# Expert results scattered to token-pair rows, 126- and 128-row score contractions, and the second FFN's routing one iteration later

### Which function is being tuned?

```python
def _L0_ffn_ref(x, router_w, w1, v1, w2, bias):
    xt = x.reshape(B * S, d)
    scores = jax.nn.softmax(xt @ router_w, axis=-1)
    expert_weights, expert_idx = jax.lax.top_k(scores, TOP_K)
    h = gelu(jnp.einsum('td,edf->tef', xt, w1)) * jnp.einsum('td,edf->tef', xt, v1)
    y = jnp.einsum('tef,efd->ted', h, w2)
    yk = jnp.take_along_axis(y, expert_idx[:, :, None], axis=1)
    out = jnp.sum(expert_weights[:, :, None] * yk, axis=1) + bias
...
def _L0_attn_ref(x, qkv_w, proj_w, proj_b, slopes):
    q = q * cos + _rotate_half(q) * sin
    k = k * cos + _rotate_half(k) * sin
    attn = jnp.einsum('bhqd,bhkd->bhqk', q, k) * SCALE + alibi
    out = jnp.einsum('bhqk,bhkd->bhqd', jax.nn.softmax(attn, axis=-1), v)
    return out @ proj_w.T + proj_b
...
x = x + 0.5 * _L0_ffn_ref(_layernorm(x), ...)
x = x + _L0_attn_ref(_layernorm(x), ...)
x = x + 0.5 * _L0_ffn_ref(_layernorm(x), ...)
```

### What was edited?

- The rows that the experts get are one element wider (129): the last holds the number of the token pair's row. Each block's result is scattered by GpSimd, from these numbers, straight to rows in token order (`yp`), in place of a plain store. After the blocks SyncE loads whole 256 KB pieces, and VectorE combines from them. The gathers and the calculation of their positions (`result_rows`) are gone.
- The contraction rows of a head's dimension are 16 apart (`t::SPREAD`), and the zeroed rows between them are contracted too: 126 rows in `scores_1` and 128 in `scores_2`, before 66 and 68.
- The two rows of maxima are sent from ACT's queue, before from SyncE's behind the stacking.
- Ranks, positions and scatter of the second FFN's routing for `b` run in the iteration after its logits, on `psD` (bank 6) in place of `psA`; the loop has one more iteration, and several steps move by one slot.
- `near_hi` is made by ACT within the blocks, before by GpSimd ahead of them; the zeroing, the far ALiBi rows and the FFN bias are spread between the result scatters.

```diff
--- before.py
+++ after.py
...
-S1_ROWS = 66
-S2_ROWS = 68
...
+SPREAD = P // HD
+FAR = len(PAIRS)
+S2_ROWS = P
+S1_ROWS = S2_ROWS - 2
 VW = 32
 RING = 3
...
-S1_SLOTS = [2, 2, 2, 2, 2, 2, 1, 1, 1, 1, 0, 0, 0, 0, 0, 0]
+S1_SLOTS = [1, 1, 2, 2, 0, 1, 1, 2, 2, 2, 1, 1, 0, 0, 0, 0]
...
-        ml = qs[0][96:96 + H, 0:2, :]
+        qk_rows = sb("qk_rows", [P, 2 * RING, H, N], BF16)
+        qs, ks = [qk_rows[:, i] for i in range(RING)], [qk_rows[:, RING + i] for i in range(RING)]
...
+        early = stage[:, 2 * N:2 * N + 3 * 2 * TB * D].rearrange("p (b k t d) -> p b k t d", b=3, k=2, t=TB)
+        late = stage[:, 0:NT * 2 * D].rearrange("p (b k t d) -> p b k t d", b=B, k=2, t=TB)
...
+        xs = [nc.dram_tensor(f"xs{r}", (BLOCK_ROWS * P + P, XW), F32, kind="Internal").ap() for r in range(2)]
+        yp = [nc.dram_tensor(f"yp{r}", (YP_ROWS, D), F32, kind="Internal").ap() for r in range(2)]
...
-                def store(n):
-                    sp.wait_ge(y_copied, n + 1)
-                    sp.dma_start(ys[r][(n - first) * P:(n - first + 1) * P, :], ysb[:, n % YS, :]).then_inc(y_stored[n % YS], 16)
...
+                        sp.wait_ge(dest_done, n // GS + 1)
...
-                    if n >= first + 3:
-                        store(n - 3)
...
+                for s in range(YS):
+                    sp.wait_ge(y_stored[s], 16 * NB // YS * (r + 1))
+                for b in range(3 if r == 0 else B):
+                    if r == 0:
+                        sp.dma_start(early[:, b], pairs(r, b)).then_inc(early_landed[b], 16)
+                    else:
+                        sp.dma_start(late[:, b], pairs(r, b)).then_inc(late_landed[b], 16)
+            def pairs(r, b):
...
-                                sp.dma_start(dst[t * HD:(t + 1) * HD, :, :], lev[:, level, s, :]
+                                sp.dma_start(dst[t::SPREAD, :, :], lev[:, level, s, :]
...
-            def max_rows(b):
-                q = qs[b % RING]
-                sp.wait_ge(ml_hi, b + 1)
-                sp.dma_start(q[S1_ROWS:S1_ROWS + 1, :, :], ml[:, 0, :]).then_inc(mrow_landed, 16)
-                sp.wait_ge(ml_done, b + 1)
-                sp.dma_start(q[S1_ROWS + 1:S2_ROWS, :, :], ml[:, 1, :]).then_inc(mrow_landed, 16)
...
+                if b + 3 < B:
+                    if b:
+                        sp.wait_ge(comb[0], 4 * (b + 3))
+                    sp.dma_start(grow, pairs(0, b + 3)).then_inc(g_landed, 16)
...
+            def destinations(g):
+                for n in range(GS * g, GS * g + GS):
+                    pool.wait_ge(xb_landed[n % XB], 16 * (n // XB + 1))
+                s = GS * g % XB
+                nc.gpsimd.tensor_copy(dest[:, GS * g:GS * g + GS], xb[:, s:s + GS, D].bitcast(U32)).then_inc(dest_done, 1)
+            def y_scatter(r, n):
+                pool.wait_ge(y_copied, n + 1)
+                pool.wait_ge(dest_done, n // GS + 1)
+                nc.gpsimd.indirect_dma_start(
+                    out=yp[r][:, :], out_offset=bass.IndirectOffsetOnAxis(ap=dest[:, n:n + 1], axis=0),
+                    in_=ysb[:, n % YS, :], in_offset=None).then_inc(y_stored[n % YS], 16)
...
+            def copy_again(b):
+                pool.wait_ge(xn_done[2], 2 * b + 2)
+                nc.gpsimd.tensor_copy(xn2_again[:, b % 2, :, 0:D], xn2[:, b % 2, :, 0:D]).then_inc(again_done[1], 1)
+                pool.wait_ge(numbers_at, 2 * b + 2)
...
+            nc.gpsimd.memset(vaug[:, :, :, :, :], 1.0).then_inc(vaug_done, 1)
+            for i in (4, 5):
+                nc.gpsimd.memset(qk_f[:, i * 2048:(i + 1) * 2048], 0.0).then_inc(zero_done, 1)
+            pool.wait_ge(numbered, 3)
             for c in range(4):
-                scatter(0, c, lambda t: xn1[:, t, :], scat1)
...
+            destinations(0)
+            for n in range(NB):
+                if n % GS == 0 and n + GS < NB:
+                    destinations(n // GS + 1)
+                y_scatter(0, n)
+                if n == 0:
...
+                if n < 4:
+                    nc.gpsimd.memset(qk_f[:, n * 2048:(n + 1) * 2048], 0.0).then_inc(zero_done, 1)
+                if n == 14:
+                    pool.wait_ge(far_landed, 16)
+                    nc.gpsimd.tensor_scalar(far_v, far_v, slope_col[:, :], 8.0, ALU.mult, ALU.mult).then_inc(far_step, 1)
+                if n == 15:
...
+                    nc.gpsimd.tensor_tensor(far_l[:, 2], far_v, far_l[:, 1], ALU.subtract).then_inc(far_step, 1)
+                if 19 <= n < 23:
+                    add_ffn_bias(0, n - 19)
...
+            for b in range(B + 2):
                 if b + 2 < B:
                     project_bias(b + 2)
+                if b >= 2:
+                    scatter(1, b - 2, lambda t, k: (xn2_again if k else xn2)[:, (t // TB) % 2, t % TB, :], scat2[(b - 2) % 2])
+                if b + 2 < B:
                     split_qk(b + 2)
-                if b >= 1:
+                if 1 <= b <= B:
+                    number_pairs(b - 1)
...
+                if 1 <= b <= B:
+                    copy_again(b - 1)
             zero_scatter(1)
-            add_ffn_bias(1)
-            all_stored(1)
-            for t in range(NT):
-                gather(1, t)
+            destinations(NG)
...
+                    if 1 <= n <= 2 * H:
+                        near_high((n - 1) // H, (n - 1) % H)
...
+                nc.scalar.activation(near_hi[i][:, h, :], dist_t_sb if i else dist_sb, ident_f, scale=slope8[:, h:h + 1]
...
+            def max_row(b, level):
+                act.wait_ge((ml_hi, ml_done)[level], b + 1)
+                act.dma_start(qs[b % RING][S1_ROWS + level:S1_ROWS + level + 1, :, :], ml[:, level, :]).then_inc(mrow_landed, 16)
...
+                    if s == 10 and b < B:
+                        oT_copy(b, 0)
+                    if s == 12 and b + 1 < B:
+                        max_high(b + 1)
+                        max_row(b + 1, 0)
+                    if s == 12 and b >= 1:
                         if b >= 3:
...
+                    if s == 12 and b + 1 < B:
+                        max_row(b + 1, 1)
+                    if s == 14 and b >= 1:
+                        xT_copy(2, b - 1, xT, psD[:, 0:N])
...
+            def copy_again(c):
+                dve.wait_ge(xn_done[0], 4 * c + 4)
+                nc.vector.tensor_copy(xn1[:, 4 * c:4 * c + 4, 1, 0:D], xn1[:, 4 * c:4 * c + 4, 0, 0:D]).then_inc(again_done[0], 1)
...
+                if r == 1:
+                    dve.wait_ge(late_landed[b], 16)
+                    rows = late[:, b]
+                elif b < 3:
+                    dve.wait_ge(early_landed[b], 16)
+                    rows = early[:, b]
+                else:
+                    dve.wait_ge(g_landed, 16 * (b - 2))
+                    rows = grow
...
+            for b in range(B + 2):
                 for s in range(16):
+                    if s == 2 and b >= 2:
+                        route_pos(1, b - 2, rank2)
+                    if s == 9 and 1 <= b <= B:
+                        attention_add(b - 1)
+                        dve.wait_ge(x2_done, b)
+                        ln_stats(2, 2 * b - 2, TB)
...
+                    if s == 15 and 1 <= b <= B:
+                        route_top(1, b - 1, lg2)
...
-                    if s == 1 and b >= 1:
+                        pe.wait_ge(sin_done, 2 * b + 4)
+                        ln_T(1, b + 2, lambda t: xnat[:, t, :], psA)
+                    if s == 1 and b >= 2:
+                        ranks(1, b - 2, rank2)
+                    if s == 1 and 1 <= b <= B:
...
+                    if s == 3 and 1 <= b <= B:
+                        if b >= 2:
+                            pe.wait_ge(rt[1], rt_at(1, b - 1, 0))
...
+                    if s == 6 and 1 <= b <= B:
+                        att_T(b - 1)
...
+                    if s == 12 and b + 1 < B:
+                        max_T(b + 1)
+                    if s == 13 and 1 <= b <= B:
+                        if b < B:
+                            pe.wait_ge(att_done, 4 * b + 2)
+                        ln_T(2, b - 1, lambda t: xn2[:, (b - 1) % 2, t, 0:D], psD)
+                    if s == 15 and 1 <= b <= B:
+                        logits(1, b - 1, xT, lg2)
...
```

More of the change, by code:

```diff
@@ L35 @@
 XB, YS = 6, 3
+XW = D + 1
+ZR = ZG + 1 + SPARE
+SCRAP = 2 * B * N
+YP_ROWS = SCRAP + P * ZR
 PAIRS = [(0, 0), (1, 0), (2, 0), (0, 1), (1, 1), (0, 2)]
-QK_ROWS = len(PAIRS) * HD
-S1_ROWS = 66
-S2_ROWS = 68
+SPREAD = P // HD
+FAR = len(PAIRS)
+S2_ROWS = P
+S1_ROWS = S2_ROWS - 2
 VW = 32
@@ L82, in macaron @@
         near_lo = [sb(f"near_lo{i}", [P, H, P], F32R) for i in range(2)]
-        qs = [sb(f"qs{i}", [P, H, N], BF16) for i in range(RING)]
-        ks = [sb(f"ks{i}", [P, H, N], BF16) for i in range(RING)]
-        ml = qs[0][96:96 + H, 0:2, :]
+        qk_rows = sb("qk_rows", [P, 2 * RING, H, N], BF16)
+        qs, ks = [qk_rows[:, i] for i in range(RING)], [qk_rows[:, RING + i] for i in range(RING)]
```

(166 more changed lines are left out.)

165 lines of the change are left out of this document (50 added, 115 removed).

### Where does the old version spend its time?

One profiled execution on the slowest core, in us unless ns is written; L12 is line 12 of the kernel. 1 busy time (PEld: TensorE's weight loads), 2 busy tenths in 40 slices (PEclk: granted clock), 3 DMA queues, 4 the chain that ended last, 5 costly groups with the idle time before them and its releaser, 6 DMA issues.

```text
span 632.1 us, 9806 instructions
## 1 busy us (share of the span) xinstructions
PE 416.6 (66%) x3132; PEld 348.6 (55%) x3132; DVE 301.5 (48%) x915; ACT 207.4 (33%) x449; POOL 243.0 (38%) x322
## 2 busy tenths in 40 slices
PE   3300599996324787978878797978961599997000
PEld 3300499996213575756566575656640599996000
DVE  4830267774242664655636365645134356654221
ACT  5400244442012135352625335344440244442000
POOL 6677980006373304244353624221235200000773
PEclk9999999998755589998979969899695699999555
DMA  9711222221114504050514122210001122211231
GB/s 295 201 46 55 70 65 63 64 63 45 40 32 54 60 1 60 19 51 25 52 34 46 36 37 37 37 32 2 18 18 45 58 62 68 64 56 35 67 79 54
DMA packets 53366, 35.52 MB, mean 56 GB/s; under 512 B 6666, under 2 KB 50666, under 8 KB 53274
## 3 DMA queue, kind: packets, MB, share of 16 engines
q1 hardware_dynamic: 48724, 25.04, 19.4%
q0 software_dynamic: 4448, 9.58, 5.1%
q10 hardware_dynamic: 144, 0.27, 0.2%
HBM read 15.93 MB, written 12.50 MB: 45 GB/s over the span
## 4 chain that ended last, share of the span: by engine, by line
PE 53%; POOL 15%; issue 9%; DMA 7%; DVE 6%; ACT 4%; SPq 3%; another core or an unknown queue 2%; POOLq 0%; ACTq 0%
PE bank L1023 8%; POOL xs L369 6%; POOL scr L379 6%; PE bank L1084 5%; PE bank L1017 4%; PE bank L1008 4%; PE bank L1009 4%; PE bank L1010 4%; PE bank L1120 4%; PE bank L1105 3%; DMA qs<-qs 3%; PE bank L1088 2%; PE bank L1087 2%; PE bank L1066 2%
## 5 line engine op out<-in xcount | busy, mean ns | idle before, releaser
L867 DVE TENSOR_REDUCE nm<-bank 128x2 f32<-128x512 f32 x128 | 85.4, 687 | 85.8 <-PE bank L1088 72.2
L379 POOL DMA_INDIRECT scr<-ys,posy x64 | 61.5, 961 | 121.9 <-DMA ys<-scr 103.5
L602 ACT ACTIVATE stage<-bank 128x512 f32<-128x512 f32 x128 | 75.3, 596 | 99.6 <-PE bank L1109 87.9
L1084 PE MATMUL bank<-ks,qs 66*128 66x256 bf16 x256 | 59.8, 322 | 17.2 <-issue 8.7
L1008 PE MATMUL bank<-wu,xbT_hi 128*128 x156 | 65.4, 419 | 2.5 <-DVE xbT_lo L804 2.5
L1023 PE MATMUL bank<-wd,scr 128*128 (+1 forms) x468 | 65.6, 276 | 0.3
L1023 PEld LDWEIGHTS bank<-wd,scr 128*128 128x128 f32 (+1 forms) x468 | 61.5, 192 | 0.6 <-issue 0.6
L1105 PE MATMUL bank<-qs,ks 68*128 68x256 bf16 x256 | 54.5, 298 | 10.5 <-DMA qs<-qs 10.5
L811 DVE COPY scr<-bank 128x256 f32<-128x256 f32 x78 | 33.1, 425 | 52.1 <-PE bank L1017 52.1
L1087 PE MATMUL bank<-near_hi,idn_r 128*128 128x256 f32 x128 | 54.2, 424 | 0.0
L999 PE MATMUL bank<-idn,scr 128*128 128x128 f32 x78 | 13.9, 290 | 59.2 <-DMA scr<-xs 59.2
(11 more groups left out here) (153 smaller groups left out, 860.8 us busy)
## 6 DMA issues: line engine op xcount, KB each, us to landing
scr<-xs SPq DMA_DIRECT2D x78, 64.0 KB, 1.8
ys<-scr SPq DMA_DIRECT2D x78, 64.0 KB, 1.5
qs<-lev SPq DMA_DIRECT2D x48, 64.0 KB
ks<-lev SPq DMA_DIRECT2D x48, 64.0 KB
stage<-in_w SPq DMA_DIRECT2D x8, 176.0 KB, 3.7
stage<-in_v SPq DMA_DIRECT2D x8, 176.0 KB, 4.5
xres<-in_x SPq DMA_DIRECT2D x4, 256.0 KB, 4.9
wd<-in_w SPq DMA_DIRECT2D x2, 512.0 KB
```

Source lines behind the costliest of these rows:

```text
L379: nc.gpsimd.indirect_dma_start(out=grow[:, n % 4, k, :], out_offset=None, in_=ys[r][:, :], in_offset=bass.IndirectOffsetOnAxis(ap=posy[:, ...
L602: nc.scalar.activation(probs[:, g % RING, kt, 2 * (hp % 2):2 * (hp % 2) + 2, :], psS2[(b * 16 + j) % 3][:, :].rearrange("p (h n) -> p h n" ...
L867: nc.vector.tensor_reduce(nm[:, qt, 2 * hp:2 * hp + 2], psS1[i % 2][:, :].rearrange("p (h n) -> p h n", h=2), AX.X, ALU.max, negate=True). ...
L1084: nc.tensor.matmul(o[:, j * N:(j + 1) * N], qs[b % RING][0:S1_ROWS, h, qt * P:(qt + 1) * P], ks[b % RING][0:S1_ROWS, h, :], start=(j == 0) ...
```

### What were the times without the change?

| | us |
|---|---|
| median of 3 runs | 633.76 (632.0 to 637.18) |
| profiled execution, its own time | 633.87 |
| its span in the profile | 632.1 |
| 0 to 63: first routing and scatter | PE busy 11.25, POOL busy 45.68 |
| 63 to 145: most of the first 39 blocks | PE busy 74.55, granted clock 1.00 |
| 145 to 190: last blocks, gather, first norms of attention | PE busy 16.37, granted clock 0.66 |
| 190 to 460: most of attention | PE busy 220.13, DVE 136.68, ACT 107.85, granted clock 0.84 |
| 460 to 490: end of attention, last scatter | PE busy 10.35, POOL 13.73 |
| 490 to 575: second 39 blocks | PE busy 78.61, granted clock 0.94 |
| 575 to 632: gather, combination, output | PE busy 5.33, POOL busy 30.40, granted clock 0.56 |

### Did it help?

Change in run time: -13.9%.

The changed kernel takes 546.25 us (median of 10 runs, 541.84 to 548.86) beside 633.78 us before (10 runs): ratio 0.8606, 95% interval 0.8574 to 0.8638, or 88 us less. The forecast was 592 us, 572 to 612.

The account below looks back on a forecast made before the run. No single limit: GpSimd's gathers behind each FFN's blocks, matmuls with a wait per iteration in attention. 633.8 - 24 - 3 - 5 - 12 + 5 gives 595, put at 592 us for a clock that falls less; range 572 to 612.

Parts of the forecast that it names:

- 3 us of gathers: Behind the first blocks: eight gathers before the first norm, 7.7 us, replaced by scatter and load; gain taken as 3 us.
- The old stall: End of the first blocks: late store at 151.21, SyncE waiting for the far ALiBi rows; 5 us gain as these come earlier.
- The costs: Zeroing and numbering ahead of the first scatter, one more scatter ahead of the last norm: some 5 us in all.

### Why was the prediction right in kind and wrong in size?

The direction and the places were right; the gain was forecast at 42 us and measured at 88.

- **The main cause of the 88 us is two removals of nearly equal size.** With the rows of q and k that DMAs stack for the scores contiguous again, and all else as changed, the kernel took 582 us; beside it, on the same chip, the changed kernel with only the rows of maxima back on SyncE's queue took 544: the spread of the rows over the partitions is worth 38 us. The end, from the last result to the last output, fell from 51.3 to 16.8 us in the traces: the 32 gathers one behind the other, replaced by plain loads, are worth 34.5 us (read from the traces, no run undoes it alone). The step order has a part too: putting back the distribution of the score steps alone cost 16 us. These three are single parts; what they are worth hangs on each other, so they don't simply add up.
- **Attention was the step that failed.** The prediction counted 12 us there, from 3 us in each of seven landings of the maxima, and laid it to a queue of their own. The seven iterations lost 49.0 us, 222.9 to 173.9, and with the stacked rows contiguous they took 205.9: 32 of the 49 us hang on the spread. The queue was the wrong part: with the maxima put back on SyncE's queue the kernel took 543.9 us, no more than with the change whole. The part that acts was in the diff and was given no time at all, since "more contraction rows leave the columns alone". That sentence is right of the matmuls (66 or 126 rows made 2 us, within the intervals), but the same edit changes where the DMAs write. Twelve transfers of 64 KB moved at about 58 GB/s into eight adjacent partitions each, and at about 105 into eight that lie 16 apart; with adjacent rows the small transfer took up to 8.27 us on the chain from a queue of its own and up to 7.18 behind them on theirs, with spread rows 1.86 and 1.84. The price of one pause was too low too: it was taken as the difference of two landings, 5.31 and 2.28 us, but behind it TensorE ran at the lower of its two clocks, 1.2 GHz (0.50 granted from 317 to 322 us of the kernel before), and matmuls that take 0.38 us a pair took 0.65.
- **The order of the steps got no term.** In the kernel before, with only the spread and the queue added, the seven iterations still took 207.6 us, the longest of them 33.9, and TensorE's waits for VectorE's row maxima grew from 8.5 to 19.2 us: 612 us, 19 us gained. Leaving out the gathers of the loop as well brought 598 us; how they cost this time stays open. In the changed kernel the landing, the gathers and nearly all waits for the maxima (1.0 us is left) are gone at once, and TensorE is idle for 1.4 us of 25.3. The worth of a part hangs on the others: the same spread gave 19 us in the old order and 38 in the new. That one wait removed uncovers the next fits the growing waits for the maxima.
- **The end was right, and its gain forecast too small,** 24 us for 34.5. Forecast from the last store on: 27.1 us, of it 3.5 for the last scatter and landing, 4.9 for a load, 11.6 for the combinations, 7.1 to the end. Measured: 2.4, 3.2, 8.9 and 2.3, sum 16.8. The combinations were priced at their mean of 364 ns each, but 24 in a row took 6.39 us: each takes 343 ns, and they start 266 ns apart. The 7.1 us were carried over from behind the last gather of the kernel before, where 6.1 of them passed from the issue of the last store to the end; the trace doesn't show why that took longer than the 2.3 us here.
- **The first FFN and the gap behind it.** At the end of the first blocks a stall was forecast to go, 5 us, and behind them 3 us of gathers. The old stall went, a wait of TensorE of 5.5 us, but the blocks gained 1.3 us only, since a new one stands earlier: GpSimd's zeroing of the score rows, now between the first result scatters, ends at 93.85 us; SyncE's list waits for it and then issues nine small loads before the next block's, and TensorE waits 2.8 us for that block until 100.68, with the clock at 0.83 in the 10 us from 100 on. The last result also lands 3.2 us after its matmul and not 1.9. Behind it, the first norm came after 5.8 us in place of 11.4, so 5.6 us where 3 were forecast; the whole gap to the first maxima shrank by 12.9 us, of which 4.4 us are the stacking (the same point came 4.4 us later with contiguous rows).
- **The costs were nearly right.** Some 5 us were forecast against the change; the traces show 7.2, of them 4.1 ahead of the first block and 3.1 ahead of the second blocks. The strongest case against it, that three result buffers are too few and each block waits 0.6 us more (642 us), didn't come: the second 39 blocks took 88.5 us, before 87.8.

### What carries over to other kernels?

Read an edit of a tile's rows twice, once for the engine that computes on them and once for the DMAs that fill them: here the second was worth 38 us and the first nothing that stands clear of the noise. When a small transfer lands late, compare the GB/s and the busy share of the DMA engines while it waits before moving it to another queue. Where several waits stand in one loop, price them together, with the clock that falls behind each, since single removals show only part of it.

### What did the runs show of the hardware?

- Copies of 64 KB in a row from one on-chip tile to eight partitions of another: about 58 GB/s with adjacent partitions and about 105 GB/s with partitions 16 apart, where the issue of twelve in 7.64 us sets a pace of 103 by itself. With packets and bytes equal (2,160 packets, 1.05 MB in 32 us) they took 29.8% of the 16 engines' time with adjacent rows and 12.1% with spread ones.
- A transfer of 8 KB on a queue of its own took up to 8.27 us to land while another queue's transfers kept the engines 60% busy and more, and 1.86 us in the chain of the kernel with spread rows.
- A scatter of 128 rows from GpSimd took 976 ns of it, and two in a row started 1.27 us apart; the second 39 blocks took 88.5 us with one each and 87.8 without.
- VectorE and ACT paused for up to 5.9 us at a time in iterations with scatters and gathers of GpSimd in a row. With spread rows in the kernel before, VectorE had six such pauses, 20.5 us, and ACT none; without the gathers VectorE had none and ACT four, 15.8 us. What releases them stays open.
